# Sums of GELU(b1) moved from GpSimd to VectorE, GpSimd's weight splits held behind the routers, tanh moved behind GELUs, and one DRAM tensor for all inputs

## The chip, the cores and the metric

The kernel runs on the 8 cores of one Trainium2 chip, the same program on each with its own rows of x; the cores don't talk to each other. A core has TensorE (PE, matmuls), VectorE (DVE), ScalarE (ACT), GpSimd (POOL) and SyncE (SP, which only issues DMAs here). The metric is the device time of the slowest core in microseconds, the median of several runs.

## The reference

x has shape 2 x 1024 x 128. Three layers follow each other; the feed-forward layer, a mixture of 4 experts of which the 2 best are taken for each token, comes twice with the same weights.

```
x = x + 0.5 * ffn(layernorm(x))      # all tokens of the batch that the core needs
x = x + attention(layernorm(x))
x = x + 0.5 * ffn(layernorm(x))      # the core's own tokens

ffn:  logits = x @ wr + br;  gates = softmax of the top 2 of 4
      h = gelu(x @ w1[e] + b1[e]);  y[e] = h @ w2[e] + b2[e]          # w1 4x128x512, w2 4x512x128
      c[e] = gelu(b1[e]) @ w2[e] + b2[e]
      out = sum over the taken e of gate[e] * (y[e] - c[e] + sum of all c)
```

`c` depends on weights alone. The attention scores x against itself, sets probabilities under 0.01 apart, and adds a term for their sum.

## The kernel before

Each core holds 1024 tokens of its batch in 8 tiles of 128 (two are its own, and come first). The first ffn runs over two chunks of 512 tokens, the last one over the 256 own tokens. Weights and activations of the first ffn are split in a high and a low part (`w1_hi`, `w1_lo`, `w2_hi`, `w2_lo`, `xT_hi`, `h_lo`), and a product is three matmuls. The loads of x come in parts 0, 1 (two tiles each) and 2 (four tiles), which hold chunk 0 in parts 0 and 1, and chunk 1 in part 2.

Everything is written out by hand: each engine has its own list of instructions, which it works through in order, and semaphores between them. The work of the first ffn is cut into 32 units: unit `u` is a hidden tile (or two half-wide ones) of an expert. Units 0 to 3 are expert 0 of chunk 0, 4 to 7 expert 1 of chunk 0, 8 to 15 the same experts of chunk 1, then experts 2 and 3. PE's `up(u)` makes the hidden tile in `h_ps`, ACT's `gelu(u)` applies the GELU, DVE's `split(u)` makes `h_lo`, and PE's `down(u)` adds it into `y_ps`. Units 0, 1, 2, 3, 5 and 7 are "direct": there `down` takes the unsplit `h_full` and raw w2, and no split is needed. The loop over u runs on each engine with `up`, `gelu` and `split` three units (LAG) ahead of `down`. `down(4)` is the first that needs `w2_lo` of expert 1. `down(12)` starts a fourth share in three banks, and so waits for `gate(0)`, where DVE multiplies the finished share 0 by its gates.

The router of a chunk is 12 small DVE operations, `router_rank` (5), `router_choice` (6, the last of them `tanh_in`, L903) and, behind ACT's tanh (L658), `router_gates` (L910, and L914 for row_gates). SP sends the gates to DRAM and back to all partitions. Semaphore `router` counts the operations. The transposes of part 2 (`x_T(2)`) wait for two of them, since they use the bank that the logits are read from.

POOL makes `rstd` (L791), `w1_lo` (L773) and `w2_lo` (L778) of experts 1 to 3, sums gelu(b1) times w2 over the four hidden tiles of each expert (L762, L766, L768), and adds shares to `y_sum` (L786). The b1 sums go to PE (`b1_shares`, L499), and DVE's `constant_columns` (L987 to L991) makes `y_shift` of them, which `gate(0)` (L941) needs. DVE normalises (L847), with statistics (L832, L837), and `var_eps` (L841) for POOL's rstd.

SP issues the loads x0, x1, w1[1], w2[0], x2, w2[1..3], w1[2], w1[3]; ACT issues w1[0] in two halves, b1 and the other constants.

Of the kernel before, what the change touches and what calls it, by code (L numbers as in the profile page):

```python
# [29 lines left out]
def build(nc, x, w1, w2, consts, out):  # L30

    E, _, H = w1.shape
    D = P
    NT = x.shape[0] // (P * D)
# [83 lines left out]
    with ExitStack() as ctx:  # L118
        def sb(name, shape, dt=F32):
            return ctx.enter_context(nc.sbuf_tensor(name, shape, dt))  # L120

# [6 lines left out]
        const_in = sb("const_in", [P, consts.shape[1]])  # L128
        b1_col, b2_col = const_in[:, 0:K], const_in[:, K:K + E]
        wr_raw, br_all = const_in[:, K + E:K + 2 * E], const_in[:, K + 2 * E:K + 3 * E]  # L130
        W_T = const_in[:, K + 3 * E:K + 3 * E + D]
# [621 lines left out]
        def _(pool):  # L753
            gp = nc.gpsimd

            def b1_tile_sum(e):

                if e == 0:
                    pool.wait_ge(gelu_b1_done, 1)
                pool.wait_ge(w2_in[e], 16)  # L760
                wait(pool, b1_pair_done, e)
                gp.tensor_tensor(b1_prod[:], w2_raw[:, w2_tiles(e), :], gelu_b1[:, w2_tiles(e)].unsqueeze(2)  # L762
                                 .to_broadcast([P, HT, D]), ALU.mult).then_inc(b1_prod_done, 1)
                pool.wait_ge(b1_prod_done, e + 1)
                wait(pool, b1_sum_done, e)
                gp.tensor_tensor(b1_pair[:], b1_prod[:, 0:2, :], b1_prod[:, 2:4, :], ALU.add).then_inc(b1_pair_done, 1)  # L766
                pool.wait_ge(b1_pair_done, e + 1)
                gp.tensor_tensor(b1_sum[:, e, :], b1_pair[:, 0, :], b1_pair[:, 1, :], ALU.add).then_inc(b1_sum_done, 1)  # L768
# [433 lines left out]
```

## Time and profile before

| | us |
|---|---|
| median of 3 runs | 105.34 (105.06 to 105.72) |
| the profiled execution | 106.24 |
| its slowest core, span | 104.4 (core 3) |
| its other cores, span | 102.2 to 103.6 |
| busy in the span of core 3: PE | 90.3 (86%) |
| DVE | 66.5 (64%) |
| ACT | 56.6 (54%) |
| POOL | 31.5 (30%) |

The page is that of core 3. Its time section cuts the span into 40 slices, and gives the busy share of each engine as a digit (tenths) and the granted clock of TensorE as PEclk (9: full, 2.4 GHz; 5: half, 1.2 GHz). In the rows of a timeline the first number is the start in us, the second the length in us, then the engine and the line of the code; in brackets stands the idle time ahead of the first instruction, and what ended it. Weight loads (PEld) run beside matmuls.

### The profile page before, as it was taken

Reading aid. Unit: us, or ns where it says so; the run is one execution under the profiler, and the core shown is the slowest. Engines: PE = TensorE matmul, PEld = TensorE weight load, DVE = VectorE, ACT = ScalarE, POOL = GpSimd, SP = SyncE. Lnnn points to the kernel's source line nnn. Section 1 sums busy time; section 2 is a strip of 40 time slices with the busy share of each in tenths; the row PEclk is TensorE's granted clock in tenths of the full one; section 3 lists DMA queues with packets and bytes.
Section 4 is the critical chain, followed back from the end, with each engine's and each line's share of the span. In section 5 each row is a group of like instructions: output and inputs, shape, how many; then the busy total and the mean of one; then the engine's idle time right before and its main releaser. Section 6 shows DMA issues by size and latency. Waiting matters only on the chain.

```text
span 104.4 us, 1535 instructions; the slowest of 8 cores (102.2 to 104.4 us)
## 1 busy us (share of the span) xinstructions
PE 90.3 (86%) x497; PEld 74.0 (71%) x497; DVE 66.5 (64%) x189; ACT 56.6 (54%) x122; POOL 31.5 (30%) x45
## 2 busy tenths in 40 slices
PE   4958899370889999999999998999787998999990
PEld 3735697350575768867888877899364997999990
DVE  1176559995412276999999976799837965432222
ACT  0612791007841478756967767340777567685600
POOL 4032099999304000505823404080500022000000
PEclk9999999999555599999999999999999999999999
DMA  0989600000380000066000000000000000000001
GB/s 8 263 214 328 220 2 0 0 0 3 50 345 13 3 0 0 3 154 251 0 0 0 0 6 0 0 3 0 0 0 0 9 0 0 0 0 6 0 0 50
DMA packets 2888, 5.05 MB, mean 48 GB/s; under 512 B 704, under 2 KB 1600, under 8 KB 2624
## 3 DMA queue, kind: packets, MB, share of 16 engines
q1 hardware_dynamic: 2160, 4.54, 14.4%
q10 hardware_dynamic: 720, 0.41, 1.4%
q8 instruction: 4, 0.07, 0.3%
q14 instruction: 4, 0.03, 0.1%
HBM read 4.80 MB, written 0.15 MB: 47 GB/s over the span
## 4 chain that ended last, share of the span: by engine, by line
PE 55%; DVE 23%; ACT 8%; DMA 4%; POOL 4%; issue 3%; DVEq 0%; ACTq 0%
PE y_ps L404 10%; PE h_ps L372 6%; PE h_ps L369 5%; DVE ffn_normed L847 5%; PE h_ps L366 5%; DMA X<-x 4%; PE y_ps L441 4%; PE y_ps L442 4%; PE y_ps L443 4%; PE h_ps L386 3%; PE h_ps L518 3%; POOL ffn_rstd L791 2%; ACT h_ps L629 2%; PE y_ps L535 2%; ACT h_hi L625 2%
## 5 line engine op out<-in xcount | busy, mean ns | idle before, releaser
L927 DVE TENSOR_TENSOR h_lo<-h_ps,h_hi 128x512 fp32r<-128x512 f32 x22 | 14.9, 689 | 10.6 <-ACT h_ps L629 6.4
L625 ACT ACTIVATE h_hi<-h_ps,const_in 128x512 fp32r<-128x512 f32 x17 | 11.7, 690 | 10.7 <-PE h_ps L372 10.7
L366 PE MATMUL h_ps<-xT_hi,w_hi 128*128 128x512 f32 (+1 forms) x40 | 16.6, 415 | 0.5 <-ACT xT_hi L610 0.5
L629 ACT ACTIVATE h_full<-h_ps,const_in 128x256 f32<-128x256 f32 (+1 forms) x28 | 12.3, 500 | 5.2 <-PE h_ps L372 5.2
L369 PE MATMUL h_ps<-xT_hi,w_lo 128*128 128x512 f32 (+1 forms) x40 | 14.6, 366 | 0.4 <-DVE w_lo L862 0.4
L372 PE MATMUL h_ps<-xT_lo,w_hi 128*128 128x512 f32 (+1 forms) x40 | 14.8, 370 | 0.3 <-DVE xT_lo L856 0.3
L629 ACT ACTIVATE h_ps<-h_ps,const_in 128x512 f32<-128x512 f32 x22 | 14.5, 658 | 0.8 <-PE h_ps L372 0.8
L441 PE MATMUL y_ps<-h_hi,w_lo 128*128 128x512 f32 x22 | 9.5, 433 | 3.9 <-DVE h_lo L927 3.6
L404 PE MATMUL y_ps<-w_raw,h_full 128*128 128x128 f32 x96 | 12.2, 275 | 0.0
L404 PEld LDWEIGHTS y_ps<-w_raw,h_full 128*128 128x128 f32 x96 | 11.4, 192 | 0.0
L786 POOL TENSOR_TENSOR y_sum<-y_sum,y_gated 128x512 f32<-128x512 f32 x5 | 6.5, 1291 | 13.6 <-DVE y_gated L941 13.5
L366 PEld LDWEIGHTS h_ps<-xT_hi,w_hi 128*128 128x128 f32 x40 | 8.0, 199 | 3.1 <-ACT xT_hi L610 1.2
L369 PEld LDWEIGHTS h_ps<-xT_hi,w_lo 128*128 128x128 f32 x40 | 8.0, 199 | 2.6 <-issue 0.8
L372 PEld LDWEIGHTS h_ps<-xT_lo,w_hi 128*128 128x128 f32 x40 | 7.8, 194 | 2.3 <-DVE xT_lo L856 1.3
L442 PE MATMUL y_ps<-h_lo,w_hi 128*128 128x512 f32 x22 | 9.2, 417 | 0.0
L443 PE MATMUL y_ps<-h_hi,w_hi 128*128 128x512 f32 x22 | 9.2, 417 | 0.0
L791 POOL TENSOR_TENSOR ffn_rstd<-ffn_var_eps,neg_half 128x2 f32<-128x2 f32 (+2 forms) x5 | 3.6, 726 | 16.7 <-DVE ffn_var_eps L841 16.6
L441 PEld LDWEIGHTS y_ps<-h_hi,w_lo 128*128 128x128 f32 x22 | 4.4, 199 | 5.6 <-issue 4.0
L968 DVE SCALAR_TENSOR_TENSOR X<-y_ps,row_gates,X 128x128 f32<-128x128 f32 x12 | 3.7, 347 | 7.1 <-PE y_ps L404 6.9
L847 DVE TENSOR_SCALAR ffn_normed<-X,ffn_mean_var,ffn_rstd 128x128 f32<-128x128 f32 x10 | 6.2, 657 | 3.3 <-POOL ffn_rstd L791 3.3
L778 POOL TENSOR_TENSOR w_lo<-w_raw,w_hi 128x512 fp32r<-128x512 f32 x4 | 5.2, 1301 | 9.1 <-ACT w_hi L610 8.7
L438 PE MATMUL y_ps<-h_full,w_raw 128*128 128x256 f32 (+1 forms) x20 | 7.1, 473 | 0.0
(141 smaller groups left out, 173.0 us busy)
## 6 DMA issues: line engine op xcount, KB each, us to landing
gate_all<-gate_dram SPq DMA_DIRECT2D x2, 1024.0 KB, 6.3
w_raw<-w SPq DMA_DIRECT2D x7, 256.0 KB, 7.3
X<-x SPq DMA_DIRECT2D x2, 128.0 KB, 4.2
w_raw<-w ACTq DMA_DIRECT2D x2, 128.0 KB, 4.8
X<-x SPq DMA_DIRECT2D x1, 256.0 KB, 6.9
const_in<-consts ACTq DMA_DIRECT2D x1, 70.0 KB, 6.9
y<-X ACTq DMA_DIRECT2D x1, 64.0 KB, 1.6
y<-X SPq DMA_DIRECT2D x1, 64.0 KB, 1.6
```

The source lines that it names most:

```text
L366: mm(ps, hi, hi_x, start=True, stop=False)
L369: mm(ps, lo, hi_x, start=False, stop=False)
L372: last = mm(ps, hi, lo_x, start=False, stop=True)
L404: last = mm(rows_ps(share, t), h_full[:, u % NBUF, i * n + t * P:i * n + (t + 1) * P], w2_raw[:, k, :], start=False, stop=(k % HT == HT - ...
L438: last = mm(ps, w2_raw[:, k, :], h_full[:, b, cols], start=start, stop=stop)
L441: mm(ps, w2_lo[:, k, :], hi, start=start, stop=False)
L442: mm(ps, w2_hi[:, k, :], lo, start=False, stop=False)
L443: last = mm(ps, w2_hi[:, k, :], hi, start=False, stop=stop)
L625: nc.scalar.activation(h_hi[:, b, cols], h_ps[:, b, cols], ACT.Gelu, bias=b1_col[:, k:k + 1])
L629: last = nc.scalar.activation(full[:, b, cols], h_ps[:, b, cols], ACT.Gelu, bias=b1_col[:, k:k + 1])
L847: ve.tensor_scalar(dst[:, t, :], X[:, t, :], norm.mean_var[:, t, 0:1], norm.rstd[:, t:t + 1], ALU.subtract, ALU.mult).then_inc(norm.y_done, 1)
L927: ve.tensor_tensor(h_lo[:, b, :], h_ps[:, b, :], h_hi[:, b, :], ALU.subtract).then_inc(h_lo_done, 1)
```

## The change

POOL's four sums over w2 are gone. DVE makes them in 16 steps of 128x128, four at a time in units 4 to 7 of its loop: one product, then three multiply-adds per expert, each waiting for the step before of its expert. POOL waits for chunk 0's tanh_in before `w2_lo` of experts 0 and 1, and for chunk 1's before `w1_lo` and `w2_lo` of expert 2. ACT's tanh of chunk 0 stands two units later, behind gelu(4) and gelu(5), and that of chunk 1 behind gelu(12). On PE the transposes of part 1 stand ahead of up(1), the logits of chunk 0 behind down(0) instead of behind up(2), and those of chunk 1 one unit later. DVE takes part 1's first statistics ahead of part 0's normalisation, the router of chunk 1 two units later, and the gates of a chunk at the head of their unit. The rest of the lists stays. The inputs are one DRAM tensor, in blocks in the order of their loads, each block with its rows one behind the other; b1 has a tile of its own.

```diff
+BLOCKS = [("x0", 256), ("w1_first0", 256), ("x1", 256), ("b1", 16), ("w1_first1", 256), ("w1_1", 512), ("w2_0", 512),
+          ("consts", 140), ("x2", 512), ("w2_1", 512), ("w2_2", 512), ("w2_3", 512), ("w1_2", 512), ("w1_3", 512)]
...
 def b1_shares():
                 pe.wait_ge(router, ROUTER_OPS + 2)
+                pe.wait_ge(b1_sum_step, K)
                 for e in range(E):
-                    pe.wait_ge(b1_sum_done, e + 1)
...
             up(0)
+            x_T(1)
             up(1)
-            x_T(1)
             up(2)
-            router_logits(0)
...
+                if u == 1:
+                    router_logits(0)
                 if u + LAG < FFN1_UNITS:
                     up(u + LAG)
-                if u == 5:
+                if u == 6:
                     router_logits(1)
...
                 if u == 0:
                     w2_split_hi(1)
+                if u == 2:
                     tanh(0)
-                if u == 5:
+                if u == 6:
                     w1_split_hi(2)
                 if u == 8:
+                    w2_split_hi(2)
+                if u == 9:
                     tanh(1)
-                if u == 9:
-                    w2_split_hi(2)
...
             rstd(ffn_norm, 3, *X_PARTS[2])
+            pool.wait_ge(router, router_ops(1) - 1)
             w2_split_lo(0)
             w2_split_lo(1)
-            for e in range(E):
-                b1_tile_sum(e)
+            pool.wait_ge(router, router_ops(2) - 1)
             w1_split_lo(2)
             w2_split_lo(2)
...
+            def b1_tile_sum(j):
+
+                if j == 0:
+                    dve.wait_ge(gelu_b1_done, 1)
+                for e in range(E):
+                    k = e * HT + j
+                    if j == 0:
+                        dve.wait_ge(w2_in[e], 16)
+                        ve.tensor_scalar(b1_sum[:, e, :], w2_raw[:, k, :], gelu_b1[:, k:k + 1], None,
+                                         ALU.mult).then_inc(b1_sum_step, 1)
+                    else:
+                        dve.wait_ge(b1_sum_step, (j - 1) * E + e + 1)
+                        ve.scalar_tensor_tensor(out=b1_sum[:, e, :], in0=w2_raw[:, k, :], scalar=gelu_b1[:, k:k + 1],
+                                                in1=b1_sum[:, e, :], op0=ALU.mult, op1=ALU.add).then_inc(b1_sum_step, 1)
...
             part_stats(0)
             w1_first_lo(0)
+            dve.wait_ge(x_in[1], 16)
+            norm_stats(ffn_norm, *X_PARTS[1])
             normalise(ffn_norm, ffn_normed, 1, *X_PARTS[0])
-            part_stats(1)
+            norm_var(ffn_norm, 2, *X_PARTS[1], X_PARTS[1][0])
...
+                if u == 2:
+                    router_gates(0)
                 if u == 4:
                     x_lo(OWN_PART - 1)
+                if 4 <= u < 4 + HT:
+                    b1_tile_sum(u - 4)
+                if u == 8:
+                    router_rank(1)
+                if u == 9:
+                    router_choice(1)
                 if u == 10:
+                    router_gates(1)
                     constant_columns()
                     gate(0)
...
-                if u == 0:
-                    router_gates(0)
-                if u == 6:
-                    router_rank(1)
-                if u == 7:
-                    router_choice(1)
-                if u == 9:
-                    router_gates(1)
```

On ACT, behind the split of w1 and w2 and the GELUs of units 0 to 3, the list before (the first row is w2_hi of expert 1; L625 and L629 together are the GELU of a split unit, L629 alone that of a direct one):

```order
L610 ACTIVATE w_hi<-w_raw 128x512
L658 ACTIVATE tanh_out<-tanh_in 128x16
L625 ACTIVATE h_hi<-h_ps,const_in 128x512
L629 ACTIVATE h_ps<-h_ps,const_in 128x512
L629 ACTIVATE h_full<-h_ps,const_in 128x512
L610 ACTIVATE xT_hi<-prep_ps 128x512
```

and of the change, at the same place:

```order
L621 ACTIVATE w_hi<-w_raw 128x512
L636 ACTIVATE h_hi<-h_ps,b_col 128x512
L640 ACTIVATE h_ps<-h_ps,b_col 128x512
L640 ACTIVATE h_full<-h_ps,b_col 128x512
L669 ACTIVATE tanh_out<-tanh_in 128x16
L621 ACTIVATE xT_hi<-prep_ps 128x512
```

The tanh has gone from ahead of gelu(4) to behind gelu(5).

On DVE, from the last operation of chunk 0's router choice on, before (L927 is the split of a unit, L856 the low part of xT of part 2, L875 begins the router of chunk 1):

```order
L903 SCALAR_TENSOR_TENSOR tanh_in<-taken_sum,logits 128x16
L910 SCALAR_TENSOR_TENSOR gates<-tanh_out,taken 128x16
L927 TENSOR_TENSOR h_lo<-h_ps,h_hi 128x512 x2
L856 TENSOR_TENSOR xT_lo<-prep_ps,xT_hi 128x512
L927 TENSOR_TENSOR h_lo<-h_ps,h_hi 128x512 x2
L875 TENSOR_TENSOR logits_lo<-prep_ps,const_in 128x16
```

and of the change, down to the same operation (L871 and L875 are the new sums, L888 begins the router of chunk 1):

```order
L916 SCALAR_TENSOR_TENSOR tanh_in<-taken_sum,logits 128x16
L940 TENSOR_TENSOR h_lo<-h_ps,h_hi 128x512
L923 SCALAR_TENSOR_TENSOR gates<-tanh_out,taken 128x16
L940 TENSOR_TENSOR h_lo<-h_ps,h_hi 128x512
L854 TENSOR_TENSOR xT_lo<-prep_ps,xT_hi 128x512
L871 TENSOR_SCALAR b_sum<-w_raw,gelu_b 128x128 x4
L875 SCALAR_TENSOR_TENSOR b_sum<-w_raw,gelu_b,b_sum 128x128 x4
L940 TENSOR_TENSOR h_lo<-h_ps,h_hi 128x512
L875 SCALAR_TENSOR_TENSOR b_sum<-w_raw,gelu_b,b_sum 128x128 x4
L940 TENSOR_TENSOR h_lo<-h_ps,h_hi 128x512
L875 SCALAR_TENSOR_TENSOR b_sum<-w_raw,gelu_b,b_sum 128x128 x4
L940 TENSOR_TENSOR h_lo<-h_ps,h_hi 128x512
```

Sixteen sums and one more split (of unit 10) now stand between xT_lo and the router of chunk 1, and the first gates stand behind the split of unit 4.

## Rows read from the trace of the kernel before

**Rows 1.** The page's first line
```profile
span 104.4 us, 1535 instructions; the slowest of 8 cores (102.2 to 104.4 us)
```

**Rows 2.** The page's 40 slices of 2.61 us, core 3
```profile
PE   4958899370889999999999998999787998999990
...
ACT  0612791007841478756967767340777567685600
...
PEclk9999999999555599999999999999999999999999
```

**Rows 3.** Chain that ended last: start us, us, engine, tile, line
```profile
30.34 0.21 PE prep_ps L466
...
31.62 1.81 PE y_ps L438 x2
...
48.12 0.23 PE y_ps L441
...
49.52 0.23 PE y_ps L441
```

**Rows 4.** View of waits: us in total, times, longest us
```profile
ACT tanh_out L658 <- DVE tanh_in L903: 8.5, 2, 8.2
```

**Rows 5.** Timeline of core 3, from 15 to 27 us
```profile
15.21 2.52 POOL L778 TENSOR_TENSOR w_lo<-w_raw,w_hi 128x512 fp32r<-128x512 f32 x2
...
15.35 4.26 DVE L847 TENSOR_SCALAR ffn_normed<-X,ffn_mean_var,ffn_rstd 128x128 f32<-128x128 f32 x4 [1.20 <-POOL ffn_rstd L791]
...
17.69 1.04 POOL L762 TENSOR_TENSOR b_prod<-w_raw,gelu_b 128x512 f32<-128x512 f32 x1
...
23.75 0.49 DVE L903 SCALAR_TENSOR_TENSOR tanh_in<-taken_sum,logits 128x16 f32<-128x16 f32 x1
...
26.49 0.76 PE L441 MATMUL y_ps<-h_hi,w_lo 128*128 128x512 f32 x1 [3.62 <-DVE h_lo L927]
```

**Rows 6.** Instructions that write X: duration ns min/median/max, starts
```profile
L1037 DVE SCALAR_TENSOR_TENSOR X<-w_sum_all,vac_share,X x2: 346/348/351, 83.5 to 83.8; 128x128 f32<-128x128 f32 x2
```

**Rows 7.** Timeline of core 3: the router of chunk 1, and a GELU
```profile
36.63 0.16 DVE L875 TENSOR_TENSOR logits_lo<-prep_ps,const_in 128x16 f32<-128x16 f32 x1
36.83 0.69 ACT L625 ACTIVATE h_hi<-h_ps,const_in 128x512 fp32r<-128x512 f32 x1 [0.84 <-PE h_ps L372]
...
37.43 0.23 DVE L886 TENSOR_TENSOR equal<-equal,before 128x64 f32<-128x64 f32 x1
...
38.71 0.21 DVE L893 TENSOR_TENSOR greater<-greater,equal 128x64 f32<-128x64 f32 x1
...
39.70 0.17 DVE L903 SCALAR_TENSOR_TENSOR tanh_in<-taken_sum,logits 128x16 f32<-128x16 f32 x1
```

**Rows 8.** Timeline of core 3, from 41.9 us to gate(0) and beyond
```profile
41.90 0.17 DVE L910 SCALAR_TENSOR_TENSOR gates<-tanh_out,taken 128x16 f32<-128x16 f32 x1
...
42.10 1.15 DVE L914 TENSOR_SCALAR row_gates<-gates 128x16 f32<-128x16 f32 x1
...
43.91 1.08 DVE L941 SCALAR_TENSOR_TENSOR y_sum<-y_ps,y_shift,gate_all 128x512 f32<-128x512 f32 x1
...
45.05 0.50 PE L441 MATMUL y_ps<-h_hi,w_lo 128*128 128x512 f32 x1 [0.23 <-DVE y_sum L941]
...
47.85 1.28 DVE L927 TENSOR_TENSOR h_lo<-h_ps,h_hi 128x512 fp32r<-128x512 f32 x2
```

**Rows 9.** Timeline of core 1: first bn_stats, and down(12)
```profile
3.52 0.49 DVE L832 BATCH_NORM_STATS2 ffn_stats<-X 128x6 f32<-128x128 f32 x2 [2.12 <-DMA X<-x]
...
42.81 0.50 PE L441 MATMUL y_ps<-h_hi,w_lo 128*128 128x512 f32 x1 [0.38 <-DVE y_sum L941]
```

**Rows 10.** Timeline of core 3, from the landing of x0
```profile
4.94 0.48 DVE L832 BATCH_NORM_STATS2 ffn_stats<-X 128x6 f32<-128x128 f32 x2 [3.54 <-DMA X<-x]
...
6.79 0.60 DVE L847 TENSOR_SCALAR ffn_normed<-X,ffn_mean_var,ffn_rstd 128x128 f32<-128x128 f32 x2 [0.61 <-POOL ffn_rstd L791]
...
13.33 0.82 DVE L841 TENSOR_SCALAR ffn_var_eps<-ffn_mean_var 128x4 f32<-128x4 f32 x1
```

More of the change, by code:

```diff
@@ L27, in wait, with build @@
         engine.wait_ge(semaphore, count)
[L30 to L34, printed above, removed]
+def build(nc, data, out):
+    E, H, D, NT = 4, 4 * P, P, 8
     HT = H // P
@@ L120, in sb, with block_of @@
             return ctx.enter_context(nc.sbuf_tensor(name, shape, dt))
+        def block_of(name):
+            at = 0
+            for other, width in BLOCKS:
+                if other == name:
+                    return data[at * P:(at + width) * P].rearrange("(p k) -> p k", p=P)
+                at += width
         def sem(name):
@@ L127, in build @@
         w2_raw, w2_hi, w2_lo = sb("w2_raw", [P, K, D]), sb("w2_hi", [P, K, D], F32R), sb("w2_lo", [P, K, D], F32R)
[L128 to L131, printed above, removed]
+        const_in = sb("const_in", [P, 3 * E + D])
+        b2_col, wr_raw, br_all = (const_in[:, i * E:(i + 1) * E] for i in range(3))
+        W_T = const_in[:, 3 * E:3 * E + D]
+        b1_col = sb("b1_col", [P, K])
         gelu_b1 = sb("gelu_b1", [P, K])
-        b1_prod, b1_pair, b1_sum = sb("b1_prod", [P, HT, D]), sb("b1_pair", [P, 2, D]), sb("b1_sum", [P, E, D])
+        b1_sum = sb("b1_sum", [P, E, D])
         wr_parts = sb("wr_parts", [P, LOGIT_W], F32R)
@@ L197, in build @@
             sem(n) for n in ("w1_hi_done", "w2_hi_done", "w1_lo_done", "w2_lo_done"))
-        b1_prod_done, b1_pair_done, b1_sum_done = sem("b1_prod_done"), sem("b1_pair_done"), sem("b1_sum_done")
+        b1_sum_step = sem("b1_sum_step")
         gelu_b1_done, const_ps, c_step, w_sum_ps, w_sum_done = (
@@ L311, in load_x @@
                 first, n = X_PARTS[part]
-                rows = x[first * P * D:(first + n) * P * D].rearrange("(p t d) -> p t d", p=P, t=n)
+                rows = block_of(f"x{part}").rearrange("p (t d) -> p t d", t=n)
                 sp.dma_start(X[:, first:first + n, :], rows).then_inc(x_in[part], 16)
             def load_w1(e):
-                sp.dma_start(w1_raw[:, e, :], w1[e, :, :]).then_inc(w1_in[e], 16)
+                sp.dma_start(w1_raw[:, e, :], block_of(f"w1_{e}")).then_inc(w1_in[e], 16)
             def load_w2(e):
-                sp.dma_start(w2_raw[:, w2_tiles(e), :], w2[e, :, :, :]).then_inc(w2_in[e], 16)
+                sp.dma_start(w2_raw[:, w2_tiles(e), :], block_of(f"w2_{e}").rearrange("p (k d) -> p k d", k=HT)).then_inc(w2_in[e], 16)
             def broadcast_gates(C):
@@ L690, in load_w1_first @@
                 cols = slice(half * H // 2, (half + 1) * H // 2)
-                act.dma_start(w1_raw[:, 0, cols], w1[0, :, cols]).then_inc(w1_first_in[half], 16)
+                act.dma_start(w1_raw[:, 0, cols], block_of(f"w1_first{half}")).then_inc(w1_first_in[half], 16)
             load_w1_first(0)
-            act.dma_start(b1_col, consts[:, 0:K]).then_inc(b1_in, 16)
+            act.dma_start(b1_col[:], block_of("b1")).then_inc(b1_in, 16)
             load_w1_first(1)
-            act.dma_start(const_in[:, K:], consts[:, K:]).then_inc(consts_in, 16)
+            act.dma_start(const_in[:], block_of("consts")).then_inc(consts_in, 16)
             load_gelu_table()
@@ L705, in _ @@
             gelu(1)
-            nc.scalar.activation(gelu_b1[:], b1_col, ACT.Gelu).then_inc(gelu_b1_done, 1)
+            nc.scalar.activation(gelu_b1[:], b1_col[:], ACT.Gelu).then_inc(gelu_b1_done, 1)
             w2_split_hi(0)
@@ L754, in _ @@
             gp = nc.gpsimd
[L756 to L768, printed above, removed]
             def w1_split_lo(e):
@@ L1173 @@
     OWN = T // PER_BATCH
-    w1_l = np.ascontiguousarray(w1)
-    w2_l = np.ascontiguousarray(w2.reshape(E, HT, P, D).transpose(0, 2, 1, 3))
-    consts = np.ascontiguousarray(np.concatenate(
-        [b1.reshape(E * HT, P).T, b2.T, wr, np.broadcast_to(br, (P, E)), W.T], axis=1))
+    half = H // 2
+    w2_l = w2.reshape(E, HT, P, D).transpose(0, 2, 1, 3)
+    blocks = {"w1_first0": w1[0, :, :half], "w1_first1": w1[0, :, half:], "b1": b1.reshape(E * HT, P).T,
+              "consts": np.concatenate([b2.T, wr, np.broadcast_to(br, (P, E)), W.T], axis=1)}
+    for e in range(E):
+        blocks[f"w1_{e}"] = w1[e]
+        blocks[f"w2_{e}"] = w2_l[e]
     in_maps = []
@@ L1186 @@
         tiles = np.concatenate([own.reshape(P, OWN // P, D), rest.reshape(P, (T - OWN) // P, D)], axis=1)
-        parts = [tiles[:, a:b].reshape(-1) for a, b in ((0, 2), (2, 4), (4, 8))]
-        in_maps.append({"x": np.ascontiguousarray(np.concatenate(parts)), "w1": w1_l, "w2": w2_l, "consts": consts})
+        for name, at, end in (("x0", 0, 2), ("x1", 2, 4), ("x2", 4, 8)):
+            blocks[name] = tiles[:, at:end]
+        in_maps.append({"data": np.concatenate([blocks[name].reshape(-1) for name, _ in BLOCKS])})
     nc = bacc.Bacc("TRN2", target_bir_lowering=False, num_devices=CORES)
```

## The prediction

> **What bounds the kernel now.** Core 3 is the core of the page: its span is 104.4 us, the shortest of the eight 102.2 [rows 1]. I read the 40 slices first (2.61 us each) [rows 2]. From slice 17 (44.4 us) to slice 23 the PE digit is 9: there the matmuls bound, one unit of `up` and `down` each 1.40 us (the `down` matmul L441 starts at 48.12 and again at 49.52) [rows 3], and the change leaves that work alone. Before it lies the loss: ACT is at 0 in slices 7 and 8, PE at 0 in slice 9, and PEclk then shows 5 in slices 10 to 13: TensorE works at 1.2 GHz instead of 2.4 from 26.1 to 36.5 us. The view of waits names the cause on ACT: tanh waited 8.2 us for tanh_in [rows 4]. Tanh stands in ACT's queue ahead of gelu(4), whose matmuls were done, so the GELU waits, `h_lo` waits, and PE waits 3.62 us for it [rows 5].
>
> The timeline says why tanh_in is late [rows 5]. The four normalisations of part 2 take 4.26 us from 15.35, beside POOL's two w2_lo (15.21 to 17.73) and its first b1 product. The first pair, with POOL idle, took 0.60 together, so 0.25 from start to start with 0.35 for one [rows 10]. The router's operations are stretched likewise: tanh_in's takes 0.49 us beside POOL's b1 sums, and the router runs from the end of the normalisations, 19.6, to 24.24 [rows 5]. For chunk 1, with POOL waiting, the same operation takes 0.17; rank goes from 36.63 to 37.66 and choice from 38.71 to 39.87, so 1.03 + 1.16 = 2.2 us instead of 4.6 [rows 7]. So a POOL that works on SBUF costs DVE here about 3.1 + 2.4 = 5.5 us on the path, and the stall costs the clock on top.
>
> The end to beat is the first `down` matmul behind gate(0): `down(12)` at 45.05 on core 3 [rows 8], 42.81 on core 1 [rows 9]. Behind it lie 104.4 - 45.05 = 59.35 us that the change keeps: the same instructions in the same order on all engines.
>
> **The change, part by part (core 3's times).** *Start.* bn_stats of part 1 (two, as the first pair 0.48) move into DVE's wait for rstd (0.61 us idle ahead of 6.79) [rows 10], if x1 has landed by then; x0 had at 4.94 and x1 is issued right behind it. Part 1 is then normalised some 0.3 earlier, and x_T(1) stands no longer behind up(1), which is half a unit of 1.40, 0.7. ACT's copy behind x_T(1), its two GELUs and w1_hi(1) come by these 1.0 to 1.2 us sooner, and so does POOL's w1_lo(1), which holds the var_eps of part 2 (0.82 us) until 14.15 [rows 10]. I move that to 12.95; the 1.20 that DVE then waits for rstd [rows 5] stay, and the normalisation begins at 14.1 instead of 15.35. Gain 1.25.
>
> *POOL held back.* The four normalisations now take 3 x 0.25 + 0.35, about 1.15, and end at 15.25; rank and choice at the quiet price end at 17.45 (it was 24.24). The logits are there: router_logits(0) runs behind down(0), near 13. Gelu(4), gelu(5) no longer wait for tanh, and tanh(0) is free at 17.5 when ACT reaches it. Now POOL is what is late: w2_lo(0), w2_lo(1) run 17.5 to 20.1 (2.52 the two [rows 5]), and `down(4)` needs the second: 20.2 instead of 26.49. PE, ready at about 19.7, waits 0.5.
>
> *PE from 20.2 to down(12).* Ups 8 to 15: 8 x 0.70. Downs 4, 6, 8 to 11: 6 x 0.70. Downs 5 and 7, of raw float32, 0.9 each: down(5) took 1.81 at half clock [rows 3]. Logits of chunk 1: eight matmuls of 128 columns, at 1.2 GHz 0.21 each, so about 0.11 at the full clock [rows 3]: 0.88. The four b1 shares, an estimate of 0.75 (less than a unit's `down`, as before). Sum 13.2: PE alone would reach down(12) at 33.4.
>
> *DVE in the same stretch.* h_lo(6) waits for gelu(6), which costs ACT two passes (0.69 one [rows 7], overlapped 1.25 the two) behind up(6): until 19.6. Then h_lo(6) and xT_lo: 1.35, to 20.95. The b1 sums are new: 4 TENSOR_SCALAR and 12 SCALAR_TENSOR_TENSOR of 128x128. The trace lacks them; the nearest row is L1037, the same operation on SBUF tiles: 0.35 us each [rows 6], so between 0.25 (the spacing of the quiet normalisations) and 0.35 each without overlap. I take 0.30: 4.8 us. POOL's four b1 products of 1.04 us and their adds go [rows 5]; they were on no path but by what they did to DVE. h_lo(8, 9, 10) 1.95 (two L927 in a row took 1.28 [rows 8]), rank 1.1, h_lo(11) 0.65, choice 1.16, to 30.6; h_lo(12) to 31.3. ACT has gelu(12) by 30.2, so it doesn't hold this. DVE is then the longest queue, and PE waits for it.
>
> *The held POOL comes back here.* At 30.65 it starts w1_lo(2) and w2_lo(2), 1.3 each, to 33.3. Before, one POOL operation lay beside this place and row_gates took 1.15 us instead of about 0.17 [rows 8]. Now two are queued: gates(1) waits for the first (32.1), row_gates for the second (33.4). The constants take 0.66 (from 43.25, the end of row_gates, to 43.91), and down(12) starts 1.14 behind gate(0)'s start [rows 8]: 35.2. If only one operation holds DVE, it is 33.85; that end stays in the range.
> The Trainium skill, SBUF — State Buffer, section Who interferes with whom, has a rule that speaks against this: a DVE instruction with two SBUF inputs, or in a 2-port mode, and a GpSimd one that reads SBUF exclude each other, whichever starts first. By that rule 35.2 stands; if only the first hold came, the sum would give 33.85 for down(12). The trace agrees for L914 (1.15 us); L910 at 41.90, also of two SBUF inputs, was not held, with 0.17 [rows 8].
>
> *Gates' broadcast.* SP sends chunk 0's some 6 us sooner, long before gate(0) reads it. Chunk 1's starts behind gates(1) at 32.2, 3.0 ahead of down(12); before it was 45.05 - 42.07 = 2.98 [rows 8], so nothing behind it shifts. *One DRAM tensor:* same bytes per partition row and same order of issue. Nothing in the trace prices its place in DRAM. x0 landed 1.4 us later on core 3 than on core 1 (first bn_stats 4.94 and 3.52) [rows 9, 10]; I take 0, and keep up to 1.4 either way in mind for the range, since all hangs on that landing.
>
> **Sum.** 45.05 - 35.2 = 9.85 us: 1.25 from the start, 5.5 from undisturbed DVE until tanh_in, 3.1 from there on (full clock less the b1 sums and the second hold). The profiled execution took 106.24 us, 1.84 above its span: 96.4. The median was 105.34, 0.9 lower; core 1 gains 42.81 - (35.2 - 1.4) = 9.0 by the same steps, which from the median gives 96.3. I say 96.4.
>
> **Rivals.**
> A, *the clock still falls.* In the forecast PE waits 35.2 - 33.4 = 1.8 us before down(12). Before, it fell after 3.6 us of idling [rows 5]; slice 7, where PE is at 3 and so idle for some 1.8 us, left it at 9 [rows 2]. If it falls, some 8 us run at half clock, twice the time for a matmul: +3 to +4, 99.9. The Trainium skill, TensorE: Matmul & The Clock Gate, HAM oscillation, names idle gaps as what brings the low clock back; the trace agrees for the long gap.
> B, *DVE is the bound and dearer than I think:* b1 steps at 0.45 us, or waits between dependent ones: +2.4, straight onto gate(0): 98.8. For it: the steps of one expert depend on each other; against: four others lie between.
> C, *the change doesn't do what it says:* DVE's slow operations have another cause than POOL. Then only the start gains and b1 costs DVE 4.8: 104 to 105. Against it: the same instructions at two prices [rows 5, 7].
> D, *slower:* the 16 b1 steps run at the disturbed price. L847 cost 4.26 / 4 = 1.07 beside POOL; 16 x 0.77 more is 12.3 us on gate(0): 47.5, and 96.4 + 12.3 = 108.7. It decides from 0.30 + 9.85 / 16 = 0.92 us a step. Against: POOL waits for the router of chunk 1 while they run.
>
> **How the numbers follow.** Forecast 0.66 (its own range 94.8 to 97.8), A 0.13, B 0.14, C 0.05, D 0.02. The likeliest gives 96.4. Low end: the PE bound of 33.4 for down(12) (-1.8), 94.7 rounded up. High end: 99.5, takes in B and part of A. A measurement here can tell about 1% from no change. Faster by over 1% (below 104.3): forecast, A, B, half of C: 0.95; same 0.03; slower 0.02.
>
> **What would show each step.** L847's four of part 2 in about 1.2 us at 14.1; tanh_in by 17.5; no wait of ACT for tanh over 1 us; w2_lo(1) landing ahead of down(4) at 20.2; PEclk at 9 throughout; b1 steps of 0.26 to 0.35; two stretched DVE operations behind the second choice; down(12) at 35.2. Wrong would be: a 5 in PEclk, down(12) beyond 37, or a first bn_stats that moved by over 1 us.

## The result, and the profile after

The changed kernel takes 95.4 us (95.3 to 95.71) against 105.34 for the kernel before: a ratio of 0.906, with a 95% interval of 0.901 to 0.910. One execution of the kernel before took 112.11 us, in a slower state of the chip, and every ratio here leaves such executions out. A second measurement gave 95.54 and 0.905 (0.902 to 0.909). The forecast was 96.4, with a range of 94.7 to 99.5.

The page after is that of core 2. Its first line and its slices (2.34 us each) answer to [rows 1, 2]; the lines in between are left out:

```profile
span 93.5 us, 1534 instructions; the slowest of 8 cores (92.4 to 93.5 us)
...
PE   3997999999999959999999989979869989999990
...
ACT  0713997748787756686686736019765677875300
...
PEclk9999999999999999999999999999999999999999
```

Behind the first slice ACT has no empty one in the first half any more, PE no zero in the middle, and PEclk is 9 from end to end: no core of this execution lost its full clock (the lowest mean of a core in any of the ten executions of the changed kernel is 0.998). POOL's busy time fell from 31.5 to 22.7 us, DVE's only from 66.5 to 65.3, since it took the b1 sums over while its other operations shrank.

The timeline of core 2, from the normalisations of part 2 to down(4), answers to [rows 5] (start us, length us, engine, line, what, and the idle time ahead with what ended it):

```profile
13.45 1.12 DVE L845 TENSOR_SCALAR ffn_normed<-X,ffn_mean_var,ffn_rstd 128x128 f32<-128x128 f32 x4 [1.20 <-POOL ffn_rstd L789]
...
16.56 0.17 DVE L916 SCALAR_TENSOR_TENSOR tanh_in<-taken_sum,logits 128x16 f32<-128x16 f32 x1
...
16.77 0.22 ACT L669 ACTIVATE tanh_out<-tanh_in 128x16 f32<-128x16 f32 x1 [0.16 <-DVE tanh_in L916]
16.82 2.54 POOL L776 TENSOR_TENSOR w_lo<-w_raw,w_hi 128x512 fp32r<-128x512 f32 x2 [3.48 <-DVE tanh_in L916]
...
17.25 0.89 DVE L923 SCALAR_TENSOR_TENSOR gates<-tanh_out,taken 128x16 f32<-128x16 f32 x1
...
19.45 0.47 PE L451 MATMUL y_ps<-h_hi,w_lo 128*128 128x512 f32 x1
```

Four normalisations in 1.12 us instead of 4.26, the router in 16.73 - 14.57 = 2.16 instead of 4.6, and ACT waits 0.16 us for tanh_in instead of 8.2. `w2_lo` of expert 1 ends at 19.36 and `down(4)` starts at 19.45. The first gates (L923, 17.25) take 0.89 us beside POOL's first w2_lo, a stretched operation that was not forecast; it costs nothing, as DVE waits 1.06 us for ACT behind it. From there to the gates of chunk 0's share, with the b1 steps (L871, L875), answering to [rows 8]:

```profile
20.40 0.87 DVE L871 TENSOR_SCALAR b_sum<-w_raw,gelu_b 128x128 f32<-128x128 f32 x4
...
21.18 1.14 DVE L875 SCALAR_TENSOR_TENSOR b_sum<-w_raw,gelu_b,b_sum 128x128 f32<-128x128 f32 x4
...
23.00 1.13 DVE L875 SCALAR_TENSOR_TENSOR b_sum<-w_raw,gelu_b,b_sum 128x128 f32<-128x128 f32 x4
...
24.65 1.13 DVE L875 SCALAR_TENSOR_TENSOR b_sum<-w_raw,gelu_b,b_sum 128x128 f32<-128x128 f32 x4
...
29.64 1.29 POOL L771 TENSOR_TENSOR w_lo<-w_raw,w_hi 128x512 fp32r<-128x512 f32 x1 [10.28 <-DVE tanh_in L916]
...
30.07 0.89 DVE L923 SCALAR_TENSOR_TENSOR gates<-tanh_out,taken 128x16 f32<-128x16 f32 x1
...
30.88 1.29 POOL L776 TENSOR_TENSOR w_lo<-w_raw,w_hi 128x512 fp32r<-128x512 f32 x1
...
30.99 1.21 DVE L927 TENSOR_SCALAR row_gates<-gates 128x16 f32<-128x16 f32 x1
...
32.86 1.07 DVE L954 SCALAR_TENSOR_TENSOR y_sum<-y_ps,y_shift,gate_all 128x512 f32<-128x512 f32 x1
...
33.99 0.50 PE L451 MATMUL y_ps<-h_hi,w_lo 128*128 128x512 f32 x1 [1.04 <-DVE y_sum L954]
```

The two operations that were to be held are held: gates(1) ends with POOL's first operation, row_gates with its second, and PE pays 1.04 us for it ahead of down(12). Behind down(12) lie 93.5 - 33.99 = 59.51 us; before it was 59.35.

### The profile page after: what moved, and what is told of

Read it like the earlier page. It is cut to its first block, busy times and chain, and to the rows that moved or that the text cites. A ratio compares the mean times of both kernels' runs of the same rounds, so it can differ in the third digit from the quotient of the medians.

```text
span 93.5 us, 1534 instructions; the slowest of 8 cores (92.4 to 93.5 us)
## 1 busy us (share of the span) xinstructions
PE 85.5 (91%) x497; PEld 71.4 (76%) x497; DVE 65.3 (70%) x205; ACT 56.8 (61%) x122; POOL 22.7 (24%) x33
## 4 chain that ended last, share of the span: by engine, by line
PE 74%; DVE 8%; DMA 7%; ACT 3%; issue 2%; POOL 1%; ACTq 1%; DVEq 0%
PE y_ps L414 11%; PE h_ps L379 8%; PE h_ps L382 7%; DMA w_raw<-data 7%; PE h_ps L376 7%; PE y_ps L448 6%; PE y_ps L451 5%; PE y_ps L452 5%; PE y_ps L453 4%; PE h_ps L396 3%; PE h_ps L528 3%; PE y_ps L545 2%; PE prep_ps L545 2%; PE h_ps L535 2%; ACT expS L691 2%
## 5 line engine op out<-in xcount | busy, mean ns | idle before, releaser
L636 ACT ACTIVATE h_hi<-h_ps,b_col 128x512 fp32r<-128x512 f32 x17 | 11.7, 689 | 8.6 <-PE h_ps L382 8.5
L376 PE MATMUL h_ps<-xT_hi,w_hi 128*128 128x512 f32 (+1 forms) x40 | 15.4, 386 | 0.5 <-ACT w_hi L621 0.5
L640 ACT ACTIVATE h_full<-h_ps,b_col 128x256 f32<-128x256 f32 (+1 forms) x28 | 12.2, 492 | 5.9 <-PE h_ps L382 5.9
L640 ACT ACTIVATE h_ps<-h_ps,b_col 128x512 f32<-128x512 f32 x22 | 14.4, 655 | 0.8 <-PE h_ps L382 0.8
L382 PE MATMUL h_ps<-xT_lo,w_hi 128*128 128x512 f32 (+1 forms) x40 | 14.0, 351 | 0.0
L414 PE MATMUL y_ps<-w_raw,h_full 128*128 128x128 f32 x96 | 12.2, 275 | 0.0
L784 POOL TENSOR_TENSOR y_sum<-y_sum,y_gated 128x512 f32<-128x512 f32 x5 | 6.4, 1286 | 13.6 <-DVE y_gated L954 13.5
L376 PEld LDWEIGHTS h_ps<-xT_hi,w_hi 128*128 128x128 f32 x40 | 7.5, 188 | 2.7 <-ACT w_hi L621 0.7
L379 PEld LDWEIGHTS h_ps<-xT_hi,w_lo 128*128 128x128 f32 x40 | 7.5, 188 | 1.8 <-issue 0.5
L382 PEld LDWEIGHTS h_ps<-xT_lo,w_hi 128*128 128x128 f32 x40 | 7.5, 188 | 1.3 <-DVE xT_lo L854 0.2
L771 POOL TENSOR_TENSOR w_lo<-w_raw,w_hi 128x512 fp32r<-128x512 f32 x3 | 3.9, 1292 | 14.1 <-DVE tanh_in L916 10.3
L552 PE MATMUL h_ps<-warm 128*128 128x512 f32 x13 | 5.7, 610 | 1.5 <-DVE warm L1065 1.5
L448 PE MATMUL y_ps<-h_full,w_raw 128*128 128x256 f32 (+1 forms) x20 | 6.1, 421 | 0.0
```

Of the source, the lines that this page charges most:

```text
L376: mm(ps, hi, hi_x, start=True, stop=False)
L379: mm(ps, lo, hi_x, start=False, stop=False)
L382: last = mm(ps, hi, lo_x, start=False, stop=True)
L414: last = mm(rows_ps(share, t), h_full[:, u % NBUF, i * n + t * P:i * n + (t + 1) * P], w2_raw[:, k, :], start=False, stop=(k % HT == HT - ...
L448: last = mm(ps, w2_raw[:, k, :], h_full[:, b, cols], start=start, stop=stop)
L636: nc.scalar.activation(h_hi[:, b, cols], h_ps[:, b, cols], ACT.Gelu, bias=b1_col[:, k:k + 1])
```

## The experiments

Times of each are compared with the kernel before on the same chip, by the ratio. The changed kernel stands at 0.905 to 0.906, and 0.010 of ratio is about 1.05 us.

The traces are sharper than the times in one place. From the start of the four normalisations of part 2 to down(12), the changed kernel takes 20.5 us on each of its eight cores, and the kernel before 28.7 to 29.7 (median 29.15). This *stretch* is given below where it says more than the time.

### The changed kernel as reference

> The changed kernel once more, as the reference for the other three of this chip: 95.4 us, ratio to before 0.906. Every theory says the same.

95.54 us, ratio 0.905 (0.902 to 0.909).

### One DRAM tensor or four

```diff
-                sp.dma_start(w1_raw[:, e, :], block_of(f"w1_{e}")).then_inc(w1_in[e], 16)
+                sp.dma_start(w1_raw[:, e, :], w1[e, :, :]).then_inc(w1_in[e], 16)
```

and likewise for x, w2, b1 and the constants, with the four tensors of the kernel before.

> The changed kernel with the inputs in four DRAM tensors again (x, w1, w2, constants), everything else kept. My theory (the loads gain nothing from one tensor): within 0.3 us of the changed kernel, 95.4, with the same landing of x0 and of the second half of w1's first tile. Rival (part of the gain at the start comes from the layout): 0.7 us or more slower, with the landings later by as much.

95.74 us, ratio 0.907 (0.904 to 0.910). That is 0.2 us from the reference, inside both intervals: the layout in DRAM gives nothing that this measurement can tell.

### POOL's first wait taken out

```diff
             rstd(ffn_norm, 3, *X_PARTS[2])
-            pool.wait_ge(router, router_ops(1) - 1)
             w2_split_lo(0)
```

> The changed kernel without POOL's first wait, so that w2_lo of experts 0 and 1 run beside the four normalisations again. My theory: the normalisations take about 1.7 us more (two holds of some 1.3 us, part of them hidden), the router ends 1.7 later at 18.4, but h_lo(4) is then done near 19.1, still ahead of down(4) at 19.45, and the hold on the first gates disappears: 95.4 plus or minus 0.4. Rival (the hold is what frees the router, and the path goes through it): 97 or more.

96.65 us, ratio 0.917 (0.914 to 0.921): 1.1 to 1.2 us slower, outside my 95.4 plus or minus 0.4 and nearer to the rival's 97. The stretch is 21.8 us, 1.3 longer. The router was late by about what I had said, and h_lo(4) came in time, but I had overlooked a queue. The timeline of its core 3:

```profile
13.38 2.52 POOL L776 TENSOR_TENSOR w_lo<-w_raw,w_hi 128x512 fp32r<-128x512 f32 x2
13.53 2.97 DVE L844 TENSOR_SCALAR ffn_normed<-X,ffn_mean_var,ffn_rstd 128x128 f32<-128x128 f32 x4 [1.20 <-POOL ffn_rstd L789]
...
18.69 0.22 ACT L669 ACTIVATE tanh_out<-tanh_in 128x16 f32<-128x16 f32 x1 [2.11 <-DVE tanh_in L915]
18.82 0.58 ACT L621 ACTIVATE xT_hi<-prep_ps 128x512 fp32r<-128x512 f32 x1
...
20.56 0.69 DVE L939 TENSOR_TENSOR h_lo<-h_ps,h_hi 128x512 fp32r<-128x512 f32 x1 [1.22 <-ACT h_ps L640]
```

The normalisations take 2.97 us instead of 1.12, tanh_in comes 1.9 later. Tanh now holds up ACT for 2.11 us, and what stands behind it there is not gelu(4) any more but the copy of xT for part 2 (18.82, against 17.22 with the hold) and gelu(6). h_lo(6) starts at 20.56 instead of 19.20, and DVE's whole queue with it; PE waits 0.98 us for the low part of xT in up(8).

### The same, with tanh one unit later

```diff
-                if u == 2:
+                if u == 3:
                     tanh(0)
...
-                if u == 2:
-                    router_gates(0)
                 if u == 4:
+                    router_gates(0)
                     x_lo(OWN_PART - 1)
```

> The changed kernel without POOL's first wait, and with tanh of chunk 0 one unit later still (behind gelu(6); its gates on DVE behind h_lo(6)). Without the second edit it took 96.65. My theory (the 1.1 us that it lost came through ACT's queue, where tanh held xT_hi of part 2 and gelu(6) for 2.1 us, not through DVE or PE): h_lo(6) back near 19.4, 95.6 us. Rival (the loss is DVE's own time in the normalisations): 96.6.

95.53 us, ratio 0.905 (0.901 to 0.909). The normalisations still take 2.96 us, and the loss is gone as far as the time can tell; the stretch is 20.8 us, so 1.0 of its 1.3 us are back and 0.3 are left. In the timeline of core 7 the copy of xT no longer waits for tanh, and h_lo(6) follows gelu(6):

```profile
14.03 2.96 DVE L844 TENSOR_SCALAR ffn_normed<-X,ffn_mean_var,ffn_rstd 128x128 f32<-128x128 f32 x4 [1.20 <-POOL ffn_rstd L789]
...
18.07 0.60 ACT L621 ACTIVATE xT_hi<-prep_ps 128x512 fp32r<-128x512 f32 x1 [0.61 <-PE prep_ps L464]
...
19.93 0.22 ACT L669 ACTIVATE tanh_out<-tanh_in 128x16 f32<-128x16 f32 x1
20.04 0.69 DVE L939 TENSOR_TENSOR h_lo<-h_ps,h_hi 128x512 fp32r<-128x512 f32 x1 [0.30 <-ACT h_ps L640]
```

So most of what the stretched normalisations cost is what stands behind tanh in ACT's queue. With tanh far enough back, w2_lo of experts 0 and 1 may run beside them at a price of 0.3 us. Whether a later tanh would also gain something with the hold in place was not tried.

### Tanh of chunk 0 back in its old place

```diff
                 if u == 0:
                     w2_split_hi(1)
-                if u == 2:
                     tanh(0)
```

> The changed kernel with tanh of chunk 0 back ahead of gelu(4). My theory: ACT waits from about 13.9 to 16.7 us for tanh_in, gelu(4), gelu(5) and the copy of xT for part 2 come 1.6 us or more later, DVE's queue behind h_lo(6) too, and gate(0) by 1.6: 97.0 us. Rival (with a quiet router the place of tanh does not matter): 95.4.

97.0 us, ratio 0.915 (0.909 to 0.920): 1.0 us slower than the changed kernel by the ratio, where I had said 1.6. The stretch is 21.65 us on seven cores, 1.1 longer. Seen on core 1, ACT waits 2.57 us for tanh_in (at 15.63) ahead of gelu(4), and PE waits 0.88 us for the low part of xT in up(8). In the changed kernel the place of tanh is worth 1 us. The term was smaller than I said; that part of the delay falls into DVE's and PE's waits is a guess that was not followed up.

On core 2 of the same execution the stretch is 23.2 us, as its clock fell. Its slices (2.42 us each):

```profile
PEclk9999999995799999999999999999999999999999
```

and PE's two waits ahead of the fall, in down(4) and up(8):

```profile
19.99 0.47 PE L451 MATMUL y_ps<-h_hi,w_lo 128*128 128x512 f32 x1 [1.09 <-POOL w_lo L775]
...
22.27 0.80 PE L382 MATMUL h_ps<-xT_lo,w_hi 128*128 128x512 f32 x1 [0.88 <-DVE xT_lo L853]
```

The other cores waited 0.80 to 0.88 us in up(8) but at most 0.3 in down(4), and kept their clock.

### The start in its old order

```diff
-            dve.wait_ge(x_in[1], 16)
-            norm_stats(ffn_norm, *X_PARTS[1])
             normalise(ffn_norm, ffn_normed, 1, *X_PARTS[0])
-            norm_var(ffn_norm, 2, *X_PARTS[1], X_PARTS[1][0])
+            part_stats(1)
...
-            x_T(1)
             up(1)
+            x_T(1)
```

> The changed kernel with part 1's statistics and transposes in their old places (behind part 0's normalisation, behind up(1)). My theory: the start's 1.25 us are given back, 96.7. Rival (the landing of the second half of w1's first tile bounds the start anyway): 95.4 to 95.8.

96.9 us, ratio 0.917 (0.911 to 0.924): 1.2 us slower, as I had said. In two of the four executions one core's mean clock is 0.982, and these took 97.28 and 97.74; the two without took 96.41 and 96.52, about 1 us above the changed kernel. Where the clock fell there is not known, since neither was profiled. In the one that was, the stretch is 20.5 us, as in the changed kernel, and all of the loss lies ahead of it. The normalisations of part 2 start at 14.07 to 14.70 us on its eight cores, against 12.38 to 14.24 in the reference (medians 14.33 and 13.15).

### The b1 sums on POOL, behind the hold

```diff
             w2_split_lo(1)
+            for e in range(E):
+                b1_tile_sum(e)
             pool.wait_ge(router, router_ops(2) - 1)
```

with POOL's old `b1_tile_sum`, and DVE's sixteen steps taken out.

> The changed kernel with the b1 sums back on POOL, behind w2_lo of expert 1 and so behind chunk 0's router. My theory: POOL sums from 19.4 to 28.7 us; DVE loses 4.3 us of b1 steps that lay partly in its waits for ACT, but rank of chunk 1 is disturbed and b1_shares wait until 28.7: about 96.4, 1 us slower. Rival (moving the sums to DVE is what the gain rests on): 98.5 or more. Second rival (DVE's b1 steps are on the path): 94.5.

95.92 us, ratio 0.907 (0.902 to 0.911), the same as the changed kernel within the intervals, where I had said 1 us slower. The stretch is 20.9 us on six cores and 21.45 on two, so 0.4 to 0.9 longer. POOL sums from 19.6 to 29.0 us and stretches one operation of chunk 1's rank, but DVE waits for ACT where the b1 steps stood. The timeline of its core 7:

```profile
22.92 0.69 DVE L941 TENSOR_TENSOR h_lo<-h_ps,h_hi 128x512 fp32r<-128x512 f32 x1 [1.86 <-ACT h_ps L640]
...
26.77 0.69 DVE L941 TENSOR_TENSOR h_lo<-h_ps,h_hi 128x512 fp32r<-128x512 f32 x1 [1.59 <-ACT h_ps L640]
...
27.78 0.79 DVE L894 TENSOR_TENSOR greater<-logits 128x64 f32<-128x64 f32 x1
...
28.57 0.45 POOL L780 TENSOR_TENSOR b_sum<-b_pair 128x128 f32<-128x128 f32 x1
```

Moving the sums to DVE, the first item of the change, is therefore worth little once POOL's work stands behind chunk 0's router: 0.4 us in most cores' traces, and nothing that the time can tell. Which engine adds matters far less than when POOL reads SBUF.

### Tanh alone, in the kernel before

```diff
                 if u == 0:
                     w2_split_hi(1)
+                if u == 2:
                     tanh(0)
```

on ACT, and the gates behind it on DVE moved likewise.

> The kernel before with only chunk 0's tanh (and the gates behind it on DVE) moved behind gelu(5). POOL's work stays beside the router. My theory: tanh_in still at 24.2 us, but gelu(4), gelu(5) and the copy of xT run in ACT's idle 8 us, down(4) at 25.0 instead of 26.5, xT_lo of part 2 at 26.3 instead of 29.2, PE idles 2.1 us instead of 3.6. If the clock then holds, gate(0) comes 6 us sooner, 99 us; if it falls as before, 3 us sooner, 102.5. Rival (the late tanh_in itself is the whole loss): 105.

103.65 us, ratio 0.981 (0.978 to 0.984): 2.0 us faster, where I had said 3 with the clock fallen and 6 with the clock held. One execution shows both of the cases that I had set apart, on cores that did the same. Core 3 and core 4 waited alike ahead of down(4) and in up(8), and then PEclk fell on core 3 and not on core 4. Core 3's slices:

```profile
PEclk9999999999555999999999999999999999999999
```

and its timeline, with down(4), the third matmul of up(8), and tanh_in of chunk 1:

```profile
23.33 0.47 PE L441 MATMUL y_ps<-h_hi,w_lo 128*128 128x512 f32 x1 [2.10 <-DVE h_lo L928]
...
25.82 0.80 PE L372 MATMUL h_ps<-xT_lo,w_hi 128*128 128x512 f32 x1 [1.10 <-DVE xT_lo L857]
...
36.21 0.17 DVE L904 SCALAR_TENSOR_TENSOR tanh_in<-taken_sum,logits 128x16 f32<-128x16 f32 x1
```

Core 4's slices:

```profile
PEclk9999999999999999999999999999999999999999
```

and the same three instructions in its timeline:

```profile
24.36 0.47 PE L441 MATMUL y_ps<-h_hi,w_lo 128*128 128x512 f32 x1 [2.09 <-DVE h_lo L928]
...
26.85 0.50 PE L372 MATMUL h_ps<-xT_lo,w_hi 128*128 128x512 f32 x1 [1.09 <-DVE xT_lo L857]
...
34.26 0.17 DVE L904 SCALAR_TENSOR_TENSOR tanh_in<-taken_sum,logits 128x16 f32<-128x16 f32 x1
```

From down(4) to tanh_in of chunk 1 core 3 takes 12.88 us and core 4 takes 9.90: the low clock (1.2 GHz for three slices) costs 3.0 us there. Over the eight cores, the two with the clock held (4 and 6) take 9.9, and the five whose clock fell 12.2 to 12.9, so the fall costs 2.3 to 3.0. In the four other executions the cores with a mean clock of 0.999 or more, on both dies, have spans of 97.7 to 99.4. Core 4's span is 99.1; cores 0 to 2, whose clock fell, are at 101.7 to 101.9. The time of this execution, 103.65, lies 1.75 above its longest span, so 99.1 answers to a time of about 101, and not to the 99 that I had said for a held clock. (Core 7, at 97.4, is a case of its own. Its clock was low at about 13 us already, only one w2_lo (14.74 to 16.01) stood beside its normalisations, and these took 1.98 us. Why its clock fell so early was not followed up.) The slowest core sets the time, and so the median is the case with the clock fallen.

### PE kept busy, in the kernel before

```diff
+                if u == 4:
+                    for _ in range(14):
+                        mm(y_ps[:, 2, :], warm[:, 0:P], warm[:], start=True, stop=True)
```

> The kernel before with 14 more matmuls of zeros (3 us at full clock) on PE, into a y_ps bank that is free there, ahead of down(4), where PE waits 3.6 us for h_lo(4). Nothing else changes, and no wait is shortened. My theory (the idle time makes the clock fall, and the fall costs about 3 us): PEclk stays at 9, gate(0) comes 3 us sooner, 102.3 us. Rival (the late tanh_in alone sets the time, the low clock is hidden behind DVE and ACT): 105.4.

103.92 us, ratio 0.982 (0.976 to 0.989). I had said 102.3, and the rival 105.4. On five cores of the profiled execution the span is 100.6 to 100.8 us, on the others 99.9, 101.5 and 102.4. Core 0, from its timeline:

```profile
21.90 3.38 PE L566 MATMUL y_ps<-warm 128*128 128x512 f32 x14
25.67 0.47 PE L441 MATMUL y_ps<-h_hi,w_lo 128*128 128x512 f32 x1 [0.38 <-DVE h_lo L930]
...
28.39 0.50 PE L372 MATMUL h_ps<-xT_lo,w_hi 128*128 128x512 f32 x1 [1.33 <-DVE xT_lo L859]
...
41.30 0.50 PE L441 MATMUL y_ps<-h_hi,w_lo 128*128 128x512 f32 x1 [0.55 <-DVE y_sum L944]
```

On core 0 of the kernel before, down(12) came at 44.21, but its normalisations had started at 15.06, and here they start at 14.53. Counted from there, useless work in PE's wait brings down(12) forward by 2.4 us. Over the cores the stretch goes from a median of 29.15 us to 26.8 on the seven whose clock held; against core 3 of before, whose clock was low for four slices, it is 2.9 shorter. No wait was shortened, so 2.4 to 2.9 us are the clock's. That the median of the times gains only 1.5 to 1.9 goes with the slowest core: on core 7 PEclk fell all the same (8 and 5 in slices 11 and 12, counted from 0), its stretch is 28.1 and its span 102.4. The one execution in which all eight cores kept a clock of 1.0 took 103.03, 2.4 below the kernel before. A gap of 1.33 us in up(8) is still there.

### The hold alone, in the kernel before

```diff
+            pool.wait_ge(router, router_ops(1) - 1)
             w2_split_lo(0)
             w2_split_lo(1)
             for e in range(E):
                 b1_tile_sum(e)
```

> The kernel before with one line more: POOL waits for chunk 0's tanh_in ahead of w2_lo of expert 0, with the b1 sums behind those as before. My theory: normalisation 1.15 and router 2.2 us, tanh_in at 18.7 instead of 24.2, down(4) near 21.4, xT_lo of part 2 near 23.8, no fall of the clock, the router of chunk 1 disturbed by the last b1 sum: down(12) near 38.5, 99 us. So this line alone is worth about two thirds of the change. Rival (the hold only moves the disturbance to chunk 1's router and to the constants): 103 or more.

100.47 us, ratio 0.953 (0.949 to 0.957): one wait is worth 5 us of the 10. The stretch is 22.8 us on all eight cores, 6.3 shorter than before. On core 3 the normalisations take 1.12 us and down(12) starts at 37.76, 0.7 sooner than I said. But it starts behind a new gap:

```profile
37.76 0.50 PE L441 MATMUL y_ps<-h_hi,w_lo 128*128 128x512 f32 x1 [2.21 <-DVE y_sum L942]
```

All eight cores have this gap, of 2.21 to 2.23 us, and on six of them the clock falls behind it for one to two slices (mean 0.983). From down(12) to the end core 3 takes 98.6 - 37.76 = 60.8 us, core 4, whose clock held, 96.7 - 37.45 = 59.3. The fall costs 1.5 us, which is as much as the time lies above the 99 that I had said.

### POOL's second wait moved behind row_gates

```diff
-            pool.wait_ge(router, router_ops(2) - 1)
+            pool.wait_ge(row_gates_done, 1)
             w1_split_lo(2)
```

> The changed kernel with POOL's second wait moved from chunk 1's tanh_in to the end of its row_gates. My theory (two POOL operations hold gates and row_gates for 0.72 + 1.04 us, and PE waits 1.04 us for gate(0)): gates and row_gates at 0.17 each, the wait of down(12) gone, 94.4 us, since PE is the bound right behind it. Rival (DVE is late anyway, or w1_lo of expert 2 becomes late for up(16)): 95.4 or more.

94.32 us, ratio 0.894 (0.891 to 0.896): 1.2 us faster than the changed kernel, and the fastest here. Its timeline:

```profile
30.51 0.17 DVE L923 SCALAR_TENSOR_TENSOR gates<-tanh_out,taken 128x16 f32<-128x16 f32 x1
30.71 0.17 DVE L927 TENSOR_SCALAR row_gates<-gates 128x16 f32<-128x16 f32 x1
30.97 1.29 POOL L771 TENSOR_TENSOR w_lo<-w_raw,w_hi 128x512 fp32r<-128x512 f32 x1 [11.18 <-DVE row_gates L927]
...
31.55 1.11 DVE L954 SCALAR_TENSOR_TENSOR y_sum<-y_ps,y_shift,gate_all 128x512 f32<-128x512 f32 x1
...
33.23 0.39 PE L451 MATMUL y_ps<-h_hi,w_lo 128*128 128x512 f32 x1
```

Both DVE operations are back at 0.17, gate(0) does not suffer from POOL beside it (1.11), and down(12) follows up(15) (its last matmul at 33.00) with no wait. The two operations now take 0.34 us instead of 2.10, which gains what PE had waited, and then PE is the bound.

Not taken apart are the later places of chunk 1's router, of its tanh and of the logits, and b1 in a tile of its own; the runs with one item moved say nothing on each of these alone.

## Why the prediction was right, and where it was off

The steps are compared from the first bn_stats on, since the landing of x0 differs between cores (4.94 on core 3 before, 3.64 on core 2 after).

| step | said | measured |
|---|---|---|
| four normalisations of part 2 | 1.15 | 1.12 |
| their end to tanh_in's end | 2.2 | 2.16 |
| POOL's two w2_lo, PE's wait for them | 2.6, 0.5 | 2.54, 0.2 (19.45 behind L382 of up(7), 19.06) |
| down(4) to PE ready for down(12) | 13.2 | 13.5 (33.99 - 1.04 - 19.45) |
| a b1 step, sixteen of them | 0.30, 4.8 | 0.22 (products), 0.28 (multiply-adds), 4.3 |
| PE's wait for gate(0) | 1.8 | 1.04 |
| first bn_stats to the normalisations of part 2 | 9.16 | 9.81 (median of the cores 9.28) |
| two holds behind choice(1) | yes | 0.89 and 1.21 |
| first bn_stats to down(12) | 30.3 | 30.35 |
| low clock before | within a net 3.1 (rival A: 3 to 4) | 2.3 to 3.0 by core (two experiments) |

*The stall and its cause* hold. The disturbed DVE was named as the cause of the late tanh_in, and the hold alone brings the normalisations to 1.12 us. The Trainium skill, SBUF — State Buffer, section Who interferes with whom, makes this an exclusive lock on a port pair. By that rule two queued POOL operations can hold two DVE operations one after the other; the trace agrees, with 0.89 and 1.21 us for gates(1) and row_gates, and moving the wait brought both to 0.17.

*The size: a miss of 1.0 us, in the base.* I subtracted 9.85 us from the profiled execution, 106.24, whose core 3 had x0 landed late: its first bn_stats is at 4.94, and the median of its eight cores is 3.72; its clock was low for one slice more than on most others, too (a stretch of 29.70 us against the median of 29.15). The median of the times before was 105.34, and 105.34 less 9.85 is 95.5, against 95.4 measured. The landing of x0, which I put at 0, did not change: the median over the cores is 3.72 before and 3.65 after. On the slowest core after it is at 3.64, so its down(12) is at 33.99 and not at 35.2. That is a move of 1.3 us against core 3, which I had named as a sign of being wrong; it says that one late core was a bad base. One DRAM tensor is not the reason, since with four the time is the same. My second reckoning, from core 1 and the median, gave 96.3 for another reason: it took 9.0 us off core 1, and there down(12) came 9.56 sooner (42.81 to 33.25), as the b1 steps were cheaper.

*Two misses that cancel.* On core 2 the way from the first bn_stats to down(12) came out within 0.1 us of the forecast, and that is in part luck. The start was 0.65 us longer than said, and the stretch from the normalisations to down(12) 0.56 shorter (20.54 against 21.1), nearly all of it the 0.5 us by which the sixteen b1 steps were cheaper. Over the eight cores the way is shorter by 9.8 us at the median (39.6 to 29.8).

*The start.* 1.25 us was said, and undoing it costs 1.2 by the ratio. The way from the first bn_stats to the normalisation of part 2 goes from 10.41 us (median, and core 3) to a median of 9.28, so 1.13. Core 2 is the worst of the eight with 9.81. There ACT's copy of the second half of w1's first tile waited 1.51 us for its DMA, and on DVE the statistics of part 2 waited 0.72 for theirs; on cores 0, 1 and 7 the copy waited 1.11, 0.86 and 0.55. So where these loads land late they bound the start, which the forecast did not say.

*The clock.* Rival A, that it falls behind the wait for gate(0), did not come, with a gap of 1.04 us and not the 1.8 of the forecast. It was a real danger: with the hold alone the same wait is 2.2 us, and on six of eight cores the clock fell behind it. With tanh in its old place two waits of 1.09 and 0.88 us were enough on one core, and with the old start some core's clock fell in two of four executions. The Trainium skill, TensorE: Matmul & The Clock Gate, section HAM oscillation, ties the low clock to PE's idle gaps. The trace agrees for the 3.6 us before, behind which all eight cores fell; shorter waits of 2.1 and 1.1 us had both outcomes on cores of one execution.

*Rivals B, C and D.* B put a b1 step at 0.45 us and D at 1.07; they took 0.22 and 0.28, with POOL idle from 19.36 to 29.64. C said that DVE's slow operations have another cause than POOL, and the hold alone refutes it.

*What I had not forecast, and what the study corrects.* I priced the move of the sums only as a cost on DVE, and never asked what the change would be worth without it. The runs show that the move is worth little (0.907 against 0.905, 0.4 us in most traces): the wait ahead of POOL's work does it. And in the changed kernel that wait matters mostly through tanh's place in ACT's queue (1.0 of 1.3 us), not through DVE's own time.

## What to carry to other kernels

An engine in order is late by what stands at the head of its queue: ask of each wait which instructions behind it could already run, and put the waiting one behind them. Keep long POOL operations on SBUF out of chains of small DVE operations, as operations of 0.17 us took 0.89 and 1.21 here beside POOL operations of 1.29, and a semaphore wait on POOL is enough for that. Waits of PE of 2.1 and 1.1 us cost 2.3 to 3.0 us more here through the clock, on some cores and not on others, and the slowest core sets the time; so judge a gap by what the clock does behind it on all cores. And take the base of a forecast from the median of the times, or from several cores counted from a common event: one core of one execution can be late by over 1 us through the landing of a single load.

## What the runs showed of the hardware that was not expected

- The granted clock is not decided by the gap alone. With tanh alone moved, PE waited 2.10 and 1.10 us on core 3 and 2.09 and 1.09 on core 4, and only core 3 fell to 1.2 GHz. With the hold alone, all cores waited 2.2 us and six of eight fell, for one to two slices. In the kernel before, behind 3.6 us all eight fell. At the low end, waits of 1.09 and 0.88 us preceded the fall of one core (tanh in its old place), while the single wait of 1.04 us in the changed kernel was followed by none in its ten executions.
- A b1 step of two SBUF inputs takes 0.34 to 0.35 us by itself and depends on the one four places ahead of it, and four of them take 1.13 to 1.14 us: they overlap, and the waits between them cost nothing that shows.
- From the start of part 2's normalisations to down(12), the eight cores of an execution at the full clock agree closely (20.50 to 20.54 us in the changed kernel, 20.47 to 20.60 in its second trace), while the landing of x0 ahead of it differs by 1.2 us between them (first bn_stats at 3.10 to 4.29).
